# A bias row written into the PSUM accumulators by ScalarE instead of added by matmuls, in a fused attention and feed-forward kernel on eight cores

## The diff under test

The two bias matmuls of every row tile go, and the accumulation no longer starts from zero: before it begins, ScalarE copies `b2all` into the accumulator. `b2all` is the bias repeated in all 128 partitions, 128x1024 f32, and lies on the memory of `borow` and `b2row`. It is made once, by two matmuls of ones with `b2row` into `pW[0]` and a ScalarE copy. The copies for row tiles 0 and 1 are written right behind it; that for row tile j+2 stands right behind `o_a(j)` and waits for it. The last row tile has its sums in two halves before and after.

```diff
--- before.py
+++ after.py
@@ -115,6 +115,7 @@
     b1s = sb("b1s", 32, F32)
     borow = sb("borow", D, BF16)
     b2row = sb("b2row", D, BF16)
+    b2all = sb("b2all", D, F32, addr["at"] - 4 * D)
     ones = sb("ones", 128, BF16)
     nhalf = sb("nhalf", 1, F32)
     q25 = sb("q25", 1, F32)
@@ -894,16 +895,13 @@
             halves = [(0,), (1,)] if j == NP - 1 else [(0, 1)]
             for hfs, ft in itertools.product(halves, range(32)):
                 for hf in hfs:
-                    put("tensor", lambda io, ft=ft, hf=hf: io.matmul(
+                    t = put("tensor", lambda io, ft=ft, hf=hf: io.matmul(
                         pO[b][:, hf * 512:(hf + 1) * 512], slot_of(g, ft, tl),
                         w2s[:, ft * 1024 + hf * 512:ft * 1024 + (hf + 1) * 512],
-                        start=(ft == 0), stop=False),
-                        after=[t_hq[32 * g + ft], pOfree[b], t_w2 if ft < 24 else t_w2b] if hf == hfs[0] else ())
-                    if ft == 31:
-                        t = put("tensor", lambda io, hf=hf: io.matmul(
-                            pO[b][:, hf * 512:(hf + 1) * 512], ones[:], b2row[:, hf * 512:(hf + 1) * 512],
-                            start=False, stop=True), inc=True)
-                        F[j, "o", hf] = t
+                        start=False, stop=(ft == 31), skip_group_check=True),
+                        after=[t_hq[32 * g + ft], pOfree[b], t_w2 if ft < 24 else t_w2b] if hf == hfs[0] else (),
+                        inc=(ft == 31))
+                    F[j, "o", hf] = t
                 if ft % 2 == 1:
                     yield
             if tl < 3:
@@ -920,6 +918,10 @@
             return put("vector", lambda io: io.bn_stats(
                 out=bst[k][:, 6 * hf:6 * hf + 6], in_=osb[j % 2][:, hf * 512:(hf + 1) * 512]),
                 after=slot_free[k] + [t], inc=True)
+
+        def o_bias(j):
+            pOfree[j % 2] = put("scalar", lambda io: io.copy(out=pO[j % 2][:], in_=b2all[:]),
+                                after=[F[j - 2, "oa"] if j > 1 else pWfree[j]], inc=True)
 
         def o_a(j):
             b = j % 2
@@ -931,8 +933,9 @@
                     op0=ALU.add, op1=ALU.subtract), after=[F[j, "o", hf], osbfree[b]], inc=True)
                 if j == NP - 1:
                     t = o_stat(j, hf, t)
-            pOfree[b] = t
             F[j, "oa"] = t
+            if j + 2 < NP:
+                o_bias(j + 2)
 
         def o_b(j):
             b = j % 2
@@ -1035,9 +1038,16 @@
         load_w2(24, "w2b", x2free[0] + x2free[1])
         t_w2b = load_w2(28, "w2b", x2free[2] + x2free[3])
         pFfree += pUfree
+        t = None
+        for hf in range(2):
+            t = put("tensor", lambda io, hf=hf: io.matmul(
+                pW[0][:, hf * 512:(hf + 1) * 512], ones[:], b2row[:, hf * 512:(hf + 1) * 512],
+                start=True, stop=True), after=[t_brow, pWfree[0]], inc=True)
+        pWfree[0] = put("scalar", lambda io: io.copy(out=b2all[:], in_=pW[0][:]), after=[t], inc=True)
         for b in range(2):
             x2infree[b], osbfree[b] = C[NP - 1, "a"], C[NP - 1, "a"]
-            otfree[b], pOfree[b] = t_c1t, pWfree[b]
+            otfree[b] = t_c1t
+            o_bias(b)
             x2_load(b)
         for g in range(NG):
             if g + 1 == NG:
```

## The computation

```python
h = x @ w1 + b1                        # 1024 -> 4096
h = round(h * 256) / 256
h = piecewise_linear_gelu(h)           # 33 breakpoints, rounded to 1/256
out = h @ w2 + b2                      # 4096 -> 1024; b2 is the second bias
out = round(out * 256) / 256
x = x + layernorm(out)
```

## Where the time went without the edit

| what | value |
|---|---|
| median of 3 runs | 1247.45 us (1246.63 to 1248.32) |
| the profiled execution's own time | 1246.88 us |
| its span on the slowest core; all cores | 1245.3 us; 1239.6 to 1245.3 us |
| PE, DVE, ACT, POOL busy over the span | 93%, 60%, 78%, 14% |
| granted TensorE clock, mean over the span, by core | 0.987 to 0.991 |
| stretch 1050 to 1180 us, of 130 us: PE, DVE, ACT busy | 130.0, 111.1, 91.6 us |
| `w2s` matmuls (L897) | 1024 of 512 columns |
| ACT `ot<-x2in`, 128x1024 f32 to 128x1024 f32 (L952) | mean 1140 ns |

### Profiler output for the unedited kernel

The page is one execution under the profiler, slowest core; times in us unless marked ns, Lnnn a source line. Parts: engine busy times, 40 slices in busy tenths (PEclk is TensorE's granted clock), DMA queues, the critical chain, the costliest instruction groups (busy, mean ns, idle before and its releaser), DMA issues.

```text
span 1245.3 us, 27151 instructions; the slowest of 8 cores (1239.6 to 1245.3 us)
## 1 busy us (share of the span) xinstructions
PE 1163.5 (93%) x11328; PEld 643.8 (52%) x11328; DVE 749.0 (60%) x1607; ACT 967.7 (78%) x1202; POOL 179.1 (14%) x357
## 2 busy tenths in 40 slices
PE   3889989999999999999987999878999999999997
PEld 2565656656566565666654444433444444444443
DVE  7876443332434333243431789996888888888842
ACT  3449999999999999999998478886666677776710
POOL 4520010010100000000010343430111111111110
PEclk9899999999999999999998999989999999999999
DMA  9953533343533312111139765546333333333211
GB/s 259 262 155 58 98 72 59 57 86 61 92 57 67 67 30 54 25 36 23 32 63 177 219 194 153 163 117 152 105 108 110 110 116 122 127 110 109 70 68 68
DMA packets 62870, 128.00 MB, mean 103 GB/s; under 512 B 9238, under 2 KB 26134, under 8 KB 62108
## 3 DMA queue, kind: packets, MB, share of 16 engines
q1 hardware_dynamic: 53900, 101.10, 27.5%
q0 software_dynamic: 8848, 25.17, 13.1%
HBM read 117.84 MB, written 25.17 MB: 115 GB/s over the span
## 4 chain that ended last, share of the span: by engine, by line
PE 74%; DVE 12%; ACT 7%; DMA 4%; POOL 1%; issue 1%; SPq 0%; DVEq 0%; POOLq 0%; ACTq 0%
PE pW L897 17%; PE pF L824 14%; PE pjb L309 12%; PE S L402 9%; PE acc L455 9%; PE pjb L341 8%; ACT P L418 6%; DMA xst<-x_full 2%; PE pja L309 2%; DVE x L700 1%; DVE bst L228 1%; PE pW L673 1%; DVE bst L229 1%; DMA w1s<-w1bf 1%; DVE g L868 1%; DVE g L862 1%
## 5 line engine op out<-in xcount | busy, mean ns | idle before, releaser
L418 ACT ACTIVATE P<-S,biasT 128x1024 bf16<-128x1024 f32 (+1 forms) x576 | 563.0, 1083 | 21.2 <-PE S L402 19.5
L824 PE MATMUL pF<-xl2T,w1s 128*128 128x512 bf16 x1024 | 260.6, 384 | 14.4 <-ACT cu L839 11.2
L897 PE MATMUL pW<-w2s,hq 128*128 128x512 bf16 x1024 | 256.5, 380 | 0.0
L455 PEld LDWEIGHTS acc<-V,P 128*128 128x128 bf16 x4352 | 162.5, 97 | 53.0 <-DVE ctx L473 10.9
L402 PE MATMUL S<-Q,K 64*128 64x512 bf16 (+3 forms) x1280 | 174.9, 350 | 14.6 <-ACT P L418 12.8
L455 PE MATMUL acc<-V,P 128*128 128x66 bf16 x4352 | 180.0, 193 | 3.7 <-DVE ctx L473 2.0
L839 ACT ACTIVATE cu<-pF,b1s 128x512 int32<-128x512 f32 x128 | 87.9, 687 | 111.8 <-PE pF L824 110.7
L824 PEld LDWEIGHTS pF<-xl2T,w1s 128*128 128x128 bf16 x1024 | 100.1, 99 | 136.0 <-ACT cu L839 13.1
L309 PE MATMUL pjb<-xlT,W 128*128 128x512 bf16 x648 | 167.0, 381 | 2.1 <-DVE kst L319 0.8
L897 PEld LDWEIGHTS pW<-w2s,hq 128*128 128x128 bf16 x1024 | 100.4, 98 | 121.5 <-issue 1.1
L319 DVE CAST kst<-pjb 128x512 bf16<-128x512 f32 x81 | 56.0, 692 | 132.5 <-PE pjb L309 128.7
(11 more groups left out here) (78 smaller groups left out, 1110.0 us busy)
## 6 DMA issues: line engine op xcount, KB each, us to landing
w1s<-w1bf SPq DMA_DIRECT2D x128, 256.0 KB, 2.8
xst<-x_full SPq DMA_DIRECT2D x32, 512.0 KB, 10.8
K<-kst SPq DMA_DIRECT2D x128, 64.0 KB, 2.0
Q<-kst SPq DMA_DIRECT2D x128, 64.0 KB, 2.3
w1bf<-w POOLq DMA_DIRECT2D x32, 256.0 KB, 3.9
w2s<-w POOLq DMA_DIRECT2D x8, 1024.0 KB, 22.0
x<-x_full SPq DMA_DIRECT2D x16, 512.0 KB, 5.0
x2scr<-x SPq DMA_DIRECT2D x16, 512.0 KB, 3.5
```

Of the source, the lines that this page charges most:

```text
L418: t = put("scalar", lambda io: io.activation(out=P3[:, :, c0:512], in_=S[s][:].rearrange("p (o c) -> p o c", o=2)[:, :, c0:512], func=AF.E ...
L455: io.matmul(acc[:, q * 66:(q + 1) * 66], P[p][:, at:at + 128], zv[:, o, j, hh, :], start=st, stop=sp, skip_group_check=True),
L824: t = put("tensor", lambda io, c=c: io.matmul(pF[b][:], w1s[n % 4][:, c * 128:(c + 1) * 128], xl2T3[g][:, c, :], start=(c == 0), stop=(c = ...
L897: put("tensor", lambda io, ft=ft, hf=hf: io.matmul(pO[b][:, hf * 512:(hf + 1) * 512], slot_of(g, ft, tl), w2s[:, ft * 1024 + hf * 512:ft * ...
```

## Measured

Run time went down by 0.67%.

The changed kernel took 1240.32 us (median of 6 runs, from 1238.13 us). Against the kernel before, measured beside it, the ratio is 0.9933 with a 95% interval of 0.9908 to 0.9959: 8.4 us faster, between 5.1 and 11.5 us. In some executions of either kernel the cores of one die run at a lower granted clock and the time is some per cent longer; the comparison uses the others alone, so the ratio and not the difference of the medians is the measure. The profiled execution took 1238.13 us; its slowest core spans 1236.6 us and its eight cores 1233.8 to 1236.6 us, where the kernel before had 1239.6 to 1245.3 us. Not only the end of the range moved: in these two profiles the cores lie 2.8 us apart where they lay 5.7 us apart.

The account below looks back on a forecast made before the run. TensorE was taken to set the pace in the second product: 6.9 us of matmuls saved less 2.6 us lost at the start gives 4.3 us, from 1247.45 to 1243.2 us, range 1240.5 to 1246.5 us.

Parts of the forecast that it names:

- Each bias matmul is worth 0.215 us, 6.9 us for 32.: Second product: TensorE has no gap, so each of 32 matmuls removed saves its start-to-start distance, 0.215 us; 6.9 us in all.
- The copies stop ScalarE for some 3.3 us per row tile, and TensorE does not feel it.: Steady part: copies wait behind VectorE's rounding, idling ScalarE 3.3 us per 27.6 us row tile; four pF buffers shield TensorE.
- TensorE waits 3.8 us for the first copy, and two new matmuls cost 0.6 us more.: Start of second product: first accumulator filled about 841.9 us, wanted at 838.1; 3.8 us wait plus 0.6 us for two matmuls.
- A half-clock stretch behind it, 1.8 us, counted half.: Start, behind the new wait: a second half-clock stretch may cost 1.8 us more; 0.9 us was counted.
- The transfer wait of 3.2 us is absorbed, 2.7 us of it.: At 851 to 854 us: TensorE's 3.2 us w1s wait shrinks because work comes later; 2.7 us counted as absorbed.
- Net at the start: 2.6 us lost.: Start of second product: 3.8 + 0.6 + 0.9 - 2.7 = 2.6 us lost, paid once.
- the forecast sum: Whole kernel: 6.9 us saved on matmuls less 2.6 us lost at the start, 4.3 us faster.

## Looking back

### Why the prediction was right in direction and too small

The kernel became 8.4 us faster, between 5.1 and 11.5 us, where 4.3 us was forecast. In what follows a core's stretch is its time from the transposes of the last row tile, just ahead of the second product, to the start of its last rounding; the half clock is the lower of the two granted clocks, 1.2 GHz, at which a matmul takes twice the time.

The cause of the measured gain has two parts. The larger one is that TensorE issues 30 matmuls fewer in a stretch where it has no gap. A kernel with all 32 bias matmuls left out and nothing in their place shortened that stretch by 6.90 us between two cores whose waits for a transfer are taken off, 0.216 us per matmul (6.7 to 7.3 us over other pairs of cores); 30 are worth 6.5 us. The other is that the changed kernel's new wait at the start costs the slowest cores nothing, because it takes the place of an older one. Before, six of the eight cores waited 1.3 to 3.2 us for a `w1s` transfer near 851 us, and the two slowest ones also ran at the half clock behind it. (A seventh stood 1.5 us at the same matmul; the profile names a ScalarE copy there, but by the program that matmul waits for the transfer and not for that copy.) After, TensorE waits 1.8 to 3.0 us for the first ScalarE copy at about 838 to 841 us, and the transfer has landed when it is wanted, but for 0.3 us on one core. With the start of the change added alone and all bias matmuls kept, the kernel took 0.9977 of its time before (0.9946 to 1.0007). With the four `w1s` transfers around 851 us left out of the kernel before, it took 0.9950 (0.9919 to 0.9980), so that older wait did cost time.

The steps, one by one. Terms of the start are measured between two cores whose first half-clock stretch is alike, core 2 before and core 6 after, the slowest of each profile.

- *Each bias matmul is worth 0.215 us, 6.9 us for 32.* Right: 0.216 us was measured. The Trainium skill, in "TensorE: Matmul & The Clock Gate", section "Wait — 56ns, not 53.3ns?", gives 215.7 ns from start to start for 512 columns at the full clock and 426.7 ns at half. The traces agree with both: 0.22 us in the steady part, and weight loads 0.42 to 0.43 us apart behind the idle time.
- *The copies stop ScalarE for some 3.3 us per row tile, and TensorE does not feel it.* Right in what counts: ScalarE idled 34.2 us in 14 row tiles ahead of the copies, 2.4 us each, and worked 1.02 us on each. TensorE waited for none of those 14, nor for ScalarE's other work there.
- *TensorE waits 3.8 us for the first copy, and two new matmuls cost 0.6 us more.* Too large, 4.4 us against 3.6 us. From the last transposes to the first matmul of the second product TensorE took 4.7 us before and 8.3 us after. Most of the difference was counted twice: the two matmuls stand ahead of the wait, so their time lies inside the 3.8 us. The wait itself was 3.0 us on two cores and 1.8 to 1.9 us on the other six, whose longer half-clock stretch ahead of it brought TensorE there later.
- *A half-clock stretch behind it, 1.8 us, counted half.* It came on the two cores with the 3.0 us wait, where it cost 1.3 us, and not on the other six. With the start added to the kernel before it came on seven of eight cores, on most of them behind waits of only 2.0 to 2.2 us.
- *The transfer wait of 3.2 us is absorbed, 2.7 us of it.* This is the step that was mis-sized most: 4.9 us came back on the slowest core. All 3.2 us of the wait were absorbed, and with it went the half clock behind it, 1.7 us more (12 matmuls in 4.3 us instead of 2.6), which the prediction never priced although the trace of the kernel before shows it. The mean granted clock of the stretch 856 to 860 us of that core was 0.74, where the changed kernel has 1.00. With the four transfers left out of the kernel before, no core's stretch was above 398.9 us, where it had been up to 403.3 us.
- *Net at the start: 2.6 us lost.* On the cores that end last it was about nothing: 3.6 + 1.3 = 4.9 us lost, where 5.3 us was forecast, and 4.9 us back, where 2.7 us was forecast. Their stretch agrees: 402.8 us before (core 2) and 395.7 us after (core 6), 7.1 us less, of which 6.9 us is the 32 matmuls.

On a core with no transfer wait the start does cost time: 2.5 us on the six cores that took 394.4 to 394.9 us, against 398.9 us before, so that the change is worth 4.4 us there. That this is close to the forecast sum is luck. By the prediction's own terms such a core would lose 5.3 us at the start and get nothing back, and gain 1.6 us.

The slowest core's last rounding came 8.8 us earlier in the traces, and 1.6 us of that was already there at the last transposes (833.40 us before, 831.76 us after), where no part of the change has run. In the profiles of the experiments that point lay between 830.3 and 834.9 us. I take it for scatter between runs; that it is that and nothing else was not shown. The interval of the measured gain, 5.1 to 11.5 us, holds the 7.1 us without it.

That the copy may serve as the start of the sum needs a condition, which the Trainium skill states in "PSUM — Partial Sum Buffer", section "The four PSUM rules": a matmul that doesn't start a group adds to what another engine wrote where an earlier matmul has marked the element, and overwrites it elsewhere. Here, by the program, the context projection and its bias, and then the row tiles before, have written every element of both accumulators. No run here started from unmarked elements.

### What to carry to other kernels

Where TensorE has no gap, a matmul is worth the distance to the next start, and a second engine with time to spare may take its work if the result is wanted much later. Price a new wait on every core, not only on the slowest: a wait ahead of a transfer whose landing it hardly moves replaces the wait for it, while on a core that never waited for the transfer it is paid in full. Work that runs before a wait lies inside it and isn't added to it. A pause of TensorE can also have a second price, the half clock behind it (1.3 and 1.7 us on the slowest cores here), so both the pause that comes and the pause that goes must be priced with it.

### What the runs showed of the hardware

- The granted clock after a pause is not the same each time. Behind the same idle of 3.8 us it fell to the lower level (0.50, which is 1.2 GHz) on most cores, and on two cores of the kernel before with four transfers left out it stayed at 1.00, which made their stretch 2.7 us shorter. Behind idle times of 1.8 to 1.9 us it stayed at the upper level (2.4 GHz) on six cores of the changed kernel; behind 2.0 us it fell on cores of the kernel before with only the start of the change added. Behind 2.98 us it fell on two cores of the changed kernel, and on core 0 of the changed kernel with four transfers left out it stayed at 1.00.
- The `w1s` transfer landed at about the same distance from the last transposes whether TensorE was late or not. On the six cores of the kernel before that the profile shows waiting for it, that was 19.9 to 21.6 us. It was 21.7 us on one core of the changed kernel and 22.2 us on one of the kernel with only the start added, the only cores of these two kernels that still waited for it. Yet their first matmul of the second product came 8.3 us behind the last transposes, against 5.9 us on core 0 before. It lands as the queue of transfers runs dry: on core 2 before, where it landed at 854.5 us, the DMA share of the three 4 us stretches from 848 us was 1.02, 0.90 and 0.00. In the changed kernel (here its core 6) the share is about 1 up to 852 us and falls to a third right after, and TensorE, which came later, found the load done:

```profile
848.00:852.00 4.00, 4.00 (x20) 1.83 (x19) 3.11 (x7) 2.87 (x6) 0.00 (x0) 1.00 1.04 292
852.00:856.00 4.00, 4.00 (x20) 1.80 (x19) 3.11 (x7) 2.84 (x6) 0.00 (x0) 1.00 0.36 127
856.00:860.00 4.00, 4.00 (x20) 1.84 (x19) 3.11 (x7) 2.32 (x4) 0.00 (x0) 1.00 0.24 72
```
